# Experts stage: first-layer and second-layer products issued in turn, and the transposes moved to the front of the step

## What was changed

TensorE's step s now begins with the transposes, of the hidden rows of block s - 2 and the input rows of block s + 1. Then it reads both weight slots, waits for the inputs, and issues two first-layer matmuls of block s and one second-layer matmul of block s - 3 in turn, six times. ScalarE and VectorE are reordered to suit, and the loop has one more step at its end.

```diff
--- before.py
+++ after.py
@@ -1518,7 +1518,7 @@
             with engine.Fori(1, BLOCKS // GATHERS - 1) as u:
                 for r in range(GATHERS):
                     body(GATHERS * u + r, r, u)
-            for s in range(BLOCKS - GATHERS, BLOCKS + 2):
+            for s in range(BLOCKS - GATHERS, BLOCKS + 3):
                 body(s, s % GATHERS, s // GATHERS)
 
         def has(s, back):
@@ -1560,23 +1560,22 @@
 
                 def body(s, r, u):
                     i = r % 2
+                    if has(s, 2):
+                        act.wait_ge(h_turned, s - 1)
+                        wait(act, y_done, s - 3)
+                        act.copy(hT_hi[i][:], turn_h[:, 0:HID]).then_inc(h_high, 1)
+                    if has(s, -1):
+                        high_x(s + 1, 1 - i)
                     if has(s, 0):
                         act.wait_ge(h_done, s + 1)
                         act.activation(relu[i][:], h_ps[i][:, 0:HID], ACT.Relu).then_inc(relu_done, 1)
                         act.wait_ge(relu_done, s + 1)
                         wait(act, h_turned, s - 1)
                         act.activation(squared[i][:], relu[i][:], ACT.Square).then_inc(square_done, 1)
-                    if has(s, 1):
-                        act.wait_ge(h_turned, s)
-                        wait(act, y_done, s - 2)
-                        act.copy(hT_hi[1 - i][:], turn_h[:, 0:HID]).then_inc(h_high, 1)
-                    if has(s, -2):
-                        high_x(s + 2, i)
-
-                for i in range(2):
-                    high_x(i, i)
+
+                high_x(0, 0)
                 split_high(act, 2, 0, w_raw, w_in, w_hi, w_high, y_done)
-                for s in range(BLOCKS + 2):
+                for s in range(BLOCKS + 3):
                     body(s, s % DEEP, s // DEEP)
                     u, c = (s + 1) // WINDOW + 2, (s + 1) % WINDOW
                     if u < EXPERTS:
@@ -1590,22 +1589,23 @@
 
                 def body(s, r, u):
                     i = r % 2
-                    if has(s, 1):
-                        dve.wait_ge(h_high, s)
-                        dve.tensor_tensor(hT_lo[1 - i][:], turn_h[:, 0:HID], f32(hT_hi[1 - i][:]), ALU.subtract).then_inc(h_low, 1)
-                    if has(s, -2):
-                        low_x(s + 2, i)
                     if has(s, 2):
-                        dve.wait_ge(y_done, s - 1)
-                        wait(dve, added[i], 16 * (DEEP // 2 * u + (r - 2) // 2 + 1 - DEEP // 2))
-                        expert = dve.value_load(block_expert[0:1, s - 2:s - 1], min_val=0, max_val=EXPERTS - 1)
-                        dve.tensor_scalar(y[(s - 2) % DEEP][:], y_ps[i][:], f32(xg[(s - 2) % GATHERS][:, bass.ds(expert + DIM, 1)]), None,
+                        dve.wait_ge(h_high, s - 1)
+                        dve.tensor_tensor(hT_lo[i][:], turn_h[:, 0:HID], f32(hT_hi[i][:]), ALU.subtract).then_inc(h_low, 1)
+                    if has(s, -1):
+                        low_x(s + 1, 1 - i)
+                    if has(s, 3):
+                        b = s - 3
+                        dve.wait_ge(y_done, b + 1)
+                        if b >= DEEP:
+                            dve.wait_ge(added[b % 2], 16 * ((b - DEEP) // 2 + 1))
+                        expert = dve.value_load(block_expert[0:1, b:b + 1], min_val=0, max_val=EXPERTS - 1)
+                        dve.tensor_scalar(y[b % DEEP][:], y_ps[b % 2][:], f32(xg[b % GATHERS][:, bass.ds(expert + DIM, 1)]), None,
                                           ALU.mult).then_inc(y_kept, 1)
 
-                for i in range(2):
-                    low_x(i, i)
+                low_x(0, 0)
                 split_low(dve, 2, 0, w_raw, w_hi, w_lo, w_high, w_low)
-                for s in range(BLOCKS + 2):
+                for s in range(BLOCKS + 3):
                     body(s, s % DEEP, s // DEEP)
                     u, c = (s + 1) // WINDOW + 2, (s + 1) % WINDOW
                     if u < EXPERTS:
@@ -1623,44 +1623,67 @@
                 def three(out, hi, lo, w_slot, cols, first, last):
 
                     w_high_part, w_low_part = (w[:, w_slot, cols].rearrange("p o n -> p (o n)") for w in (w_hi, w_lo))
-                    pe.matmul(out, lo, w_high_part, start=first, stop=False)
-                    pe.matmul(out, hi, w_high_part, start=False, stop=False)
-                    return pe.matmul(out, hi, w_low_part, start=False, stop=last)
+                    yield pe.matmul(out, lo, w_high_part, start=first, stop=False)
+                    yield pe.matmul(out, hi, w_high_part, start=False, stop=False)
+                    yield pe.matmul(out, hi, w_low_part, start=False, stop=last)
+
+                def slot_of(b):
+                    return bass.ds(pe.value_load(block_plan[0:1, bass.ds(b, 1)], min_val=0, max_val=W_SLOTS - 1), 1)
+
+                def hidden_products(i, w_slot):
+                    for k in range(KD):
+                        ks = slice(k * P, (k + 1) * P)
+                        yield from three(h_ps[i][:, 0:HID], xT_hi[i][:, ks], xT_lo[i][:, ks], w_slot, slice(k * HID, (k + 1) * HID), k == 0, k == KD - 1)
+
+                def output_products(i, w_slot):
+                    for m in range(MH):
+                        ms = slice(m * P, (m + 1) * P)
+                        yield from three(y_ps[i][:], hT_hi[i][:, ms], hT_lo[i][:, ms], w_slot,
+                                         slice(KD * HID + m * DIM, KD * HID + (m + 1) * DIM), m == 0, m == MH - 1)
 
                 def body(s, r, u):
                     i = r % 2
-                    if has(s, 0):
+                    if has(s, 2):
+                        pe.wait_ge(square_done, s - 1)
+
+
+                        wait(pe, h_low, s - 2)
+                        for m in range(MH):
+                            last = pe.transpose(turn_h[:, m * P:(m + 1) * P], squared[i][:, m * P:(m + 1) * P], ident[:])
+                        last.then_inc(h_turned, 1)
+                    if has(s, -1):
+                        turn(s + 1, (r + 1) % GATHERS, u + (r + 1) // GATHERS)
+                    hidden_part, output_part = has(s, 0), has(s, 3)
+                    if hidden_part:
+                        h_slot = slot_of(s)
+                    if output_part:
+                        y_slot = slot_of(s - 3)
+                    if hidden_part:
                         if r % WINDOW == 0:
                             window = 2 * u + r // WINDOW
                             pe.wait_ge(w_low, W_CHUNK * (min(window + 2, EXPERTS) if isinstance(u, int) else window + 2))
-                        w_slot = bass.ds(pe.value_load(block_plan[0:1, bass.ds(s, 1)], min_val=0, max_val=W_SLOTS - 1), 1)
                         pe.wait_ge(x_low, s + 1)
-                        for k in range(KD):
-                            ks = slice(k * P, (k + 1) * P)
-                            last = three(h_ps[i][:, 0:HID], xT_hi[i][:, ks], xT_lo[i][:, ks], w_slot, slice(k * HID, (k + 1) * HID), k == 0, k == KD - 1)
-                        last.then_inc(h_done, 1)
-                    if has(s, 1):
-                        pe.wait_ge(square_done, s)
-
-
-                        wait(pe, h_low, s - 1)
-                        for m in range(MH):
-                            last = pe.transpose(turn_h[:, m * P:(m + 1) * P], squared[1 - i][:, m * P:(m + 1) * P], ident[:])
-                        last.then_inc(h_turned, 1)
-                    if has(s, -2):
-                        turn(s + 2, (r + 2) % GATHERS, u + (r + 2) // GATHERS)
-                    if has(s, 2):
-                        w_slot = bass.ds(pe.value_load(block_plan[0:1, bass.ds(s - 2, 1)], min_val=0, max_val=W_SLOTS - 1), 1)
-                        if not has(s, 1):
-                            pe.wait_ge(h_low, s - 1)
-                        for m in range(MH):
-                            ms = slice(m * P, (m + 1) * P)
-                            last = three(y_ps[i][:], hT_hi[i][:, ms], hT_lo[i][:, ms], w_slot,
-                                         slice(KD * HID + m * DIM, KD * HID + (m + 1) * DIM), m == 0, m == MH - 1)
-                        last.then_inc(y_done, 1)
+                    if output_part:
+                        if not has(s, 2):
+                            pe.wait_ge(h_low, s - 2)
+                    if hidden_part and output_part:
+                        hidden_now, output_now = hidden_products(i, h_slot), output_products(1 - i, y_slot)
+                        for n in range(MH * 3):
+                            next(hidden_now)
+                            last_h = next(hidden_now)
+                            last_y = next(output_now)
+                        last_h.then_inc(h_done, 1)
+                        last_y.then_inc(y_done, 1)
+                    elif hidden_part:
+                        for last_h in hidden_products(i, h_slot):
+                            pass
+                        last_h.then_inc(h_done, 1)
```

(5 more changed lines are left out.)

## What the kernel has to compute

```python
x = x + tanh(g_xattn) * xattn(layernorm(x), ctx, pos, pos, Wq, Wkv, Wout, bout)
xf = layernorm(x)                        # 2048 tokens x 512
idx, w = route(xf, Wr, br)               # each token: 6 of 32 experts, with weights
gate = zeros(T, 32).at[arange(T)[:, None], idx].add(w)
for w1, w2, g in zip(W1, W2, gate.T):    # w1 256 x 512, w2 512 x 256
    acc += g[:, None] * (square(relu(xf @ w1.T)) @ w2.T)
x = x + tanh(g_ffn) * (square(relu(xf @ Ws1.T)) @ Ws2.T + acc)
```

## The kernel as it stood

| | us |
|---|---|
| median of 3 runs | 1451.06 |
| range | 1449.74 to 1451.38 |
| profiled execution | 1449.77 |
| its span in the profile | 1448.1 |
| TensorE matmul busy | 1268.1 (88%) |
| TensorE weight loads busy | 893.2 (62%) |
| VectorE busy | 961.7 (66%) |
| ScalarE busy | 715.2 (49%) |
| GpSimd busy | 542.7 (37%) |

### Profiler output for the unedited kernel

How to read it: one execution, slowest core, us unless ns; L and a number is a source line. 1 busy time by engine, 2 the same in 40 slices (tenths; PEclk the granted TensorE clock), 3 DMA queues, 4 the chain that set the end, 5 groups by cost and what they waited for, 6 DMA issues and landing times. The chain is left out here.

```text
span 1448.1 us, 27299 instructions
## 1 busy us (share of the span) xinstructions
PE 1268.1 (88%) x7520; PEld 893.2 (62%) x7521; DVE 961.7 (66%) x1868; ACT 715.2 (49%) x1282; POOL 542.7 (37%) x468
## 2 busy tenths in 40 slices
PE   4999799999999999967999952679999999999960
PEld 3787344444444444425777741579988898888860
DVE  5876557777777777725655566957766676667633
ACT  3333167777777777752322210045655565565520
POOL 1333112121222121202111211057777777787850
PEclk9999569999999999987999985989999999999995
DMA  5778759888989898635333212078999999879519
GB/s 196 196 203 220 203 161 228 218 207 221 229 218 210 229 221 216 168 109 174 117 133 118 74 39 70 2 219 200 205 207 205 201 211 206 167 185 199 89 19 348
DMA packets 190990, 254.86 MB, mean 176 GB/s; under 512 B 45720, under 2 KB 113304, under 8 KB 186816
## 3 DMA queue, kind: packets, MB, share of 16 engines
q1 hardware_dynamic: 155936, 184.70, 46.6%
q0 software_dynamic: 32672, 65.08, 21.8%
q10 hardware_dynamic: 2304, 4.20, 0.8%
HBM read 160.79 MB, written 109.84 MB: 187 GB/s over the span
## 5 line engine op out<-in xcount | busy, mean ns | idle before, releaser
L673 DVE TENSOR_REDUCE a_tops<-a_top_ps 128x1 f32<-128x512 f32 x512 | 329.5, 685 | 130.3 <-PE a_top_ps L734 130.3
L627 ACT ACTIVATE a_probs<-a_logit_ps 128x1024 f32<-128x1024 f32 x256 | 257.6, 1024 | 72.6 <-PE a_logit_ps L744 71.4
L1549 POOL DMA_INDIRECT sums_scr<-e_y,row_token x128 | 204.0, 1594 | 68.6 <-issue 29.5
L734 PE MATMUL a_top_ps<-k_op,q_op 48*128 48x512 f32 x512 | 187.9, 525 | 3.1 <-DVE a_tops L673 3.1
L597 POOL TENSOR_TENSOR a_less_hi<-a_minus,a_one 4x512 fp32r<-4x512 f32 x32 | 33.0, 1031 | 361.0 <-ACT a_minus L633 361.0
L1626 PE MATMUL e_h_ps<-w_hi,e_xT_lo 128*128 x512 | 148.8, 291 | 4.2 <-DVE e_xT_lo L1589 2.8
L734 PEld LDWEIGHTS a_top_ps<-k_op,q_op 48*128 48x128 f32 x512 | 79.4, 192 | 118.3 <-DVE a_tops L673 78.0
L1545 POOL DMA_INDIRECT xg<-xn_scr,row_token x120 | 134.3, 1120 | 44.4 <-issue 28.9
L1628 PE MATMUL e_h_ps<-w_lo,e_xT_hi 128*128 x512 | 145.5, 284 | 0.0
L1627 PE MATMUL e_h_ps<-w_hi,e_xT_hi 128*128 x512 | 145.4, 284 | 0.0
L757 PE MATMUL a_av_ps<-a_probs,a_v_ones 128*32 128x512 f32 x1024 | 139.0, 615 | 1.3 <-ACT a_probs L627 0.8
(11 more groups left out here) (305 smaller groups left out, 2535.8 us busy)
## 6 DMA issues: line engine op xcount, KB each, us to landing
wt_scr<-a_w_turned SPq DMA_DIRECT2D x32, 1024.0 KB, 4.3
w_raw<-wt_scr SPq DMA_DIRECT2D x128, 256.0 KB, 4.7
w_raw<-in_L_ffn_W SPq DMA_DIRECT2D x32, 512.0 KB, 4.8
a_w_raw<-in_L_ffn_W SPq DMA_DIRECT2D x32, 512.0 KB, 4.7
q_op<-qT_scr SPq DMA_DIRECT2D x192, 64.0 KB, 4.4
k_op<-kT_scr SPq DMA_DIRECT2D x192, 64.0 KB, 4.6
sums_scr<-m_zeros POOLq DMA_DIRECT2D x18, 256.0 KB, 2.3
p_x<-in_x SPq DMA_DIRECT2D x4, 1024.0 KB, 12.5
```

The source lines that it names most:

```text
L627: act.activation(probs[s % 2][:, 2 * slot:2 * slot + 2, :].rearrange("p j q -> p (j q)"), logit_ps[slot][:], ACT.Exp, scale=1.0 / math.sqr ...
L673: dve.reduce_max(tops[i][:, head, c:c + 1], top_ps[odd][:], AX.X).then_inc(top_found, 1)
L734: pe.matmul(top_ps[odd][:], q_op[i][rows, pair, c * P:(c + 1) * P], k_op[i][rows, pair, :], start=True, stop=True).then_inc(top_scored, 1)
L1549: pool.indirect_dma_start(out=sums_scr[b % 2], out_offset=bass.IndirectOffsetOnAxis(ap=row_token[:, b:b + 1], axis=0), in_=y[b % DEEP][:], ...
```

## Timing with the edit

Change in run time: +2.7%.

The kernel with the change takes 1487.97 us (median of 5 runs, 1486.64 to 1491.99) against 1449.95 us before, measured beside it: a ratio of 1.0269, with a 95% interval of 1.0250 to 1.0288. It is slower by 38 us.

What follows compares the result with a forecast made beforehand. It took TensorE to bound the kernel, busy 49.58 of 50 us. Saving 8.5 us x 0.4, losing about 5 us of issue and 1 us of fill, summed to +2 us: 1453 us, range 1436 to 1474.

Steps and rivals of the forecast that it cites:

- the price of issue: Between TensorE's transposes and first product: two plan-number reads there lose about 5 us; 13 to 25 us if as dear as VectorE's.
- the array of TensorE bounds the stage: In a 50 us window of the second layer's weight loads: TensorE busy for 49.58 us, at a granted clock of 1.00.
- the products cost the same in turn as layer by layer: Twelve first-layer and six second-layer products on TensorE: as much mixed as unmixed, 2.9 us a step.
- VectorE's 0.38 us: Time VectorE needs ahead of an instruction with a plan number read into it; used as measure for TensorE's reads.
- 8.5 us of short stops: TensorE's steps over the undisturbed 3.41 us: 0.07 us each, about 8.5 us in all, of which 0.4 saved.
- one more pipeline step: The extra step of the deeper pipeline: about 1 us of fill lost.
- a weight load hidden behind a longer product: First-layer products' 0.013 us over their columns, hidden by 512-column products: 10 us saved, 1441 us; strongest case for faster, chance 0.34.

## Afterwards

### Why the prediction was wrong

The step that failed is the price of issue. The prediction put the two register reads between the transposes and the products at about 5 us in all, and its sum had no term for a wait of TensorE's instruction stream ahead of them. Behind such a wait the step grew by 0.32 us, which makes up the 38 us.

The main cause of the 38 us: the change put TensorE's wait for VectorE's hidden low part at the front of the step, ahead of two register reads. The transposes go into a single PSUM tile and must wait until that part has been taken from it; VectorE comes to it late, behind a y multiply that waits for the end of the products and behind a weight split. TensorE's instruction stream stood at that wait in 78 of the 87 steps that show it, 0.38 us a step on average (0.46 us between the records around it, where 0.08 is usual), and had two reads with their register work, about 1.6 us, left behind it before the next product. That stream had no room for the stand: before the change it needed 3.42 us of a step of 3.52 us. The step went from 3.52 to 3.84 us. With the two reads moved ahead of the wait and nothing else altered, the kernel took 1451.99 us, 1.0002 of the kernel before (0.9983 to 1.0021).

Step by step:

- That the array of TensorE bounds the stage, because it is busy in 49.58 of 50 us: half the picture. The instruction stream that feeds it was as full. In the kernel before it takes, from one wait for the hidden low part to the next, 0.82 us for two reads and 2.60 us for register work and issue, 3.42 us beside a step of 3.52 us on average, and it hardly rests: from 1000 to 1380 us its records lie less than 0.15 us apart but for 32 places, 14 us together. The profile's page shows no engine for it, as register instructions are not counted as busy. One more unused read a step in the kernel before raised it from 1450.0 to 1522.39 us, in one run. The Trainium skill says in "Advanced Engine Details and Errata", Sequencer Loop, that the sequencer reads one instruction after the other, pushes those of the engine into a queue and runs control instructions itself. The trace agrees: the wait's record ended at 1103.756, 1.17 us ahead of the first weight load of the transposes that it guards, and every read, wait and address sum stands in it in a row.
- That the products cost the same in turn as layer by layer: right. They took 2.92 us a step after and 2.98 before; with the layers issued whole again but all else as changed, the kernel took 1489.62 us, against 1487.97 us with the change.
- That a read hides if it takes half of VectorE's 0.38 us, and costs 0.1 to 0.2 us a step if it takes as much, weighed at 5 us in the sum: this is the term that was mis-sized. A read takes 0.41 us on average and 0.38 us of register work go with it, about 0.8 us. Two of them fit where the stream does not stand ahead of them (3.53 us a step with the reads moved ahead); behind the wait the step is 0.32 us longer, 40 us in 126 steps; and a third in the kernel before cost 0.55 us a step. The Trainium skill gives about 600 ns as the floor of a tensor_load in "DMA: Bandwidth & Descriptors", Latency and other measured facts. The trace does not agree for this read of one element: 281 ns at the least, 289 in the median; only with its register work does it pass that.
- That no wait moves: never said, but the sum had no term for one, and this is the term that was missing: 0.38 us a step of standing. With VectorE's hidden low part put ahead of the weight split, and TensorE untouched, the kernel took 1472.26 us, 16 us less than with the change. With a second PSUM tile, so that the front wait is for an older block, it took 1468.62 us, 19 us less; the second wait that this needs takes 0.106 us of a full stream.
- That 0.4 of the 8.5 us of short stops might be saved, and that one more pipeline step costs about 1 us: both small, whatever they are (with 5 us of issue they add up to +2.6 us, put at +2). With the reads moved ahead, which has the deeper pipeline and no stand, the kernel is within 0.2% of before, so the two together came to nothing that shows.
- That faster had a chance of 0.34, by a weight load hidden behind a longer product: nothing of it appeared, as the eighteen products take 2.90 us in the median before and 2.93 us after.

What stays open: in the kernel with two PSUM tiles, what the 19 us are that it still loses against the kernel before, and what held the stream twice for about 2 us.

### What to carry to other kernels

An engine that looks busy can be limited by its instruction stream as well: add up its reads, register work and separate waits for one step and compare that with the step, as the profile's page leaves them out of the busy times. When an order is changed, look at what each wait that stands by itself now has behind it in the stream, and try the register reads ahead of such a wait rather than behind it. Ask of a wait at the front of a step when its answer comes in the other engine's order, not only which block it is for.

### What the runs showed of the hardware

- TensorE's register read of one element took 281 to 1057 ns, 289 in the median and 0.41 us on average, with about 0.38 us of register work beside it; VectorE's 0.38 us ahead of its y multiply is not a measure for it.
- With VectorE's hidden low part ahead of its weight split, the stream's work without the reads hardly varied where the wait did not stand: 2.56 us a step with a spread of 0.04 us. In the kernel before it was 2.60 us, with a spread of 0.21 us.
- A wait that stands by itself in TensorE's stream costs about 0.1 us of it even when its answer is there (0.106 us in the median from the second wait's start to the next instruction's, with two PSUM tiles).
- Products of 256 and 512 columns into different PSUM tiles cost the same in turn as in runs: 2.92 us for eighteen either way.
